# Two planned stages in place of one for the stacked queries and keys of a four-layer graph-attention kernel

## The chip, the cores and the metric

The kernel runs on one core of a Trainium2 chip. The metric is the device time of one execution in microseconds (us); lower is better. Three executions of the kernel before took 2033.56, 2040.36 and 2041.47 us, median 2040.36.

## The reference, cut to what matters

The input is `x`, 8 batch elements of 1024 nodes with 128 features in float32, and an adjacency matrix of 1024 by 1024. Four graph-attention layers follow one another. After each, the input of the layer is added and the sum is normalised.

```python
x = _layernorm(x + _L0_gnn_ref(...))   # 8 heads, leaky-relu scores, prior from adj
x = _layernorm(x + _L1_gnn_ref(...))   # 1 head, leaky-relu scores, relu
x = _layernorm(x + _L2_gnn_ref(...))   # 4 heads, softmax within chunks of 128 keys
x = _layernorm(x + _L3_gnn_ref(...))   # 4 heads, masked softmax over all keys
```

The change is in layers 2 and 3, whose core is this (layer 3; layer 2 clips the scores at -10 and 10, takes the softmax within each chunk and has an inner norm of its own):

```python
q = (x @ wq.T + bq).reshape(b, n, H, HD).transpose(0, 2, 1, 3)     # H = 4, HD = 32
k = (x @ wk.T + bk).reshape(b, n, H, HD).transpose(0, 2, 1, 3)
scores = jnp.einsum('bhnd,bhmd->bhnm', q, k) / jnp.sqrt(jnp.float32(HD))
scores = jnp.where(adj[None, None] == 0, -jnp.inf, scores)
attn = jnp.nan_to_num(jax.nn.softmax(scores, axis=-1), nan=0.0)
out = jnp.einsum('bhnm,bhmd->bhnd', attn, v)
```

## The kernel before, in words

**A pipeline over the batch.** The eight batch elements go through the four layers one behind the other, shifted by some 228 us of plan time (`SLOT`). While one element is in layer 2 or 3, the next is in layer 0 or 1, so TensorE, VectorE (DVE), ScalarE (ACT) and GpSimd (POOL) work on different layers at once.

**Stages and the planner.** The work is cut into stages such as `("mul", b, g, jt, q)`. `stages` (line 195 on) gives each one a due time and the stages that it needs. `in_turn` then simulates the five engines with the durations in `WORK`. A free engine takes, of the stages whose inputs are known, the one that is due first. The result of a stage is known after its `WORK` time and a tail; for a DMA stage it is known `LANDING` us after the stage ends. What comes out is one order of stages per engine (and the PSUM banks), and each engine runs its order from top to bottom, waiting on semaphores. The planner's numbers set the order alone, not the time on the chip. An engine that waits holds up everything behind it in its order. That goes for SP as well, whose queue carries nearly all DMAs of the kernel.

**Queries and keys of layers 2 and 3.** A projection `q` or `k` (line 1492) gives a PSUM tile of 128 x 1024. Stage `hi` (ACT, line 1029) writes its float16 part into `hilo`, stage `lo` (DVE, line 1332) the float16 rest. The scores want the parts of one head stacked over 96 partitions: `qs` holds high, high, low, and `ks` high, low, high. Moving data from one set of partitions to another takes a trip through a DRAM scratch tensor, `parts_d`. That is the stage `stack` of SP, for each layer, batch element and matrix:

- it waits until `lo` has freed the PSUM tile, and from the second element on until the first score of the element before is there;
- it stores `hilo` into `parts_d` (line 857, 512 KB);
- it waits for the last scores of the element before, which read the old `qs` and `ks` (line 861);
- it waits until its own store has landed (line 866);
- it issues three loads of 256 KB, one for each third of `qs` or `ks` (line 869).

There are 32 such stages: 2 layers, 8 elements, 2 matrices. The scores `sc` (PE lines 1522 and 1523) and, in layer 3, the row maxima `mx` (PE line 1506, DVE line 1350, ACT line 1041) wait for all six loads.

**What else SP carries.** In layer 0 a product on DVE (`mul`, line 1160) needs a tile `edges` (loaded by `edge`, line 807, two buffers) and a row tile `rho` (line 798, five buffers). A sum on PE follows (`gmm`, line 1429). For layer 3 SP also loads `absrow` (`abl`, line 828) and writes the row maxima into `qs` (`mrd`, line 878, `qs<-mrow`). `ld` and `st` load and store `x` (lines 840 and 850).

**The other names in the rows below.** `vals` (DVE line 1340) are the values of layers 2 and 3 with their bias, and `H` (DVE line 1170) is the normalised result of layer 0.

Of the kernel before, what the change touches and what calls it, by code (L numbers as in the profile page):

```python
# [16 lines left out]
NT = 8  # L17
# [40 lines left out]
    "dve": dict(mul=1.25, hn=1.0, xadd=1.12, xadd1=1.26, stat=2.25, gam=4.34, norm=2.15, top=1.4, tau=1.28, dm=0.4,  # L58
                vp=0.7, top1=1.3, dm1=0.25, vm1=0.65, l1=1.35, lo=1.2, vb=1.13, mxr=1.17, mrl=0.2, mto=0.1, mu=0.62, absn=0.6, abs8=0.65, eps=0.67, edm=1.2, lw=3.0),
    "pool": dict(clip=1.15, ad=1.35, res=2.35),  # L60
    "sp": dict(gx=0.5, rowd=0.5, rho=0.5, edge=0.5, adjn=0.5, absd=0.5, abl=0.5, ld=0.5, st=0.5, stack=1.0, mrd=0.5,
               eds=0.5, loads=3.0),
}
TAIL = {"pe": 0.18, "act": 0.11, "dve": 0.09, "pool": 0.05, "sp": 0.0}
LANDING = dict(adjt=8.0, eds=3.5, loads=6.0, gx=4.0, rowd=2.5, rho=5.5, edge=4.0, adjn=4.0, absd=3.0, abl=3.0, ld=4.5, st=3.5, stack=8.0, mrd=2.5)


def width(stage):
# [124 lines left out]
def stages(B, seq):  # L193
# [4 lines left out]
    def step(t, stage, *inputs):  # L198
        due[stage] = t
        after[stage] = [s for s in inputs if s is not None]  # L200
# [16 lines left out]
    def project(t, layer, b):  # L217
        x = ("xtc", layer, b)
        use(t, ("xt", layer, b), x, ("norm", b, 4 if layer == 3 else layer - 1), ("lw",))
        step(t + 2.0, x, ("xt", layer, b), *seq.xT_freed_by(layer, b))  # L220
        if layer == 1:
            use(t + 4.0, ("bc", b, 0), ("top1", b, 0), x)
            use(t + 6.0, ("bc", b, 1), ("rho1", b), x)
            step(t + 6.0, ("top1", b, 0), ("bc", b, 0), when(b, "dm1", b - 1, 1))
            step(t + 7.0, ("top1", b, 1), ("bc", b, 1), ("top1", b, 0))
            step(t + 8.0, ("rho1", b), ("top1", b, 1), seq.row_freed_by(("rho1", b)), when(b, "l1", b - 1, 7))
            for half in range(2):
                t1 = t + 9.0 + 4.0 * half
                use(t1, ("val1", b, half), ("vm1", b, half), x)
                step(t1 + 1.0, ("dm1", b, half), ("val1", b, half), ("top1", b, 0))  # L230
                step(t1 + 2.0, ("wg1", b, half), ("dm1", b, half), ("top1", b, 1), when(b, "l1mm", b - 1, 7))
                step(t1 + 3.0, ("vm1", b, half), ("wg1", b, half), seq.u3_freed_by("vm1", b))
            return
        older = seq.parts_before(layer, b)
        for i, m in enumerate("qk"):
            t1 = t + 4.0 + 4.0 * i
            use(t1, (m, layer, b), ("lo", layer, b, i), x)
            step(t1 + 1.0, ("hi", layer, b, i), (m, layer, b), when(older, "stack", *(older or ()), i), when(not older, "mul", 0, 1, NT - 1, 3),
                 when(not older, "eds", NT - 1))
            step(t1 + 2.0, ("lo", layer, b, i), ("hi", layer, b, i))  # L240
            step(t1 + 3.0, ("stack", layer, b, i), ("lo", layer, b, i),
                 *(("sc", layer, b - 1, 2 * NT - 1, h) for h in range(4) if b))
        use(t + 12.0, ("v", layer, b), ("vb", layer, b), x)
        step(t + 13.0, ("vb", layer, b), ("v", layer, b), when(b, "av", layer, b - 1, 2 * NT - 1))
# [252 lines left out]
def build(nc, x, xT_in, adj, adjT, w0, a0s, a0d, beta0, wo0, w1, a1, w2, b2, gamma2, beta2, w3, b3, out):  # L497
# [34 lines left out]
    with ctx:  # L532
# [232 lines left out]
        def _(sp):  # L765
# [6 lines left out]
            for stage in order["sp"]:  # L772
                name, key = stage[0], stage[1:]
                if name == "gx":
                    b, = key
# [17 lines left out]
                elif name == "rho":  # L793
                    b, h = key
                    sp.wait_ge(s_rowd, 16 * (b + 1))
                    if seq.row_freed_by(stage):
                        sp.wait_ge(*row_freed(stage))
                    sp.dma_start(rho_buf(stage), rows_d[b % 2, h:h + 1, :].broadcast_to([P, N]))\
                        .then_inc(row_loaded(b, h)[0], 16)
                elif name == "edge":  # L800
                    b, g, jt = key
                    sp.wait_ge(s_adjT[jt], 32)
                    i = edge_no[key] % EDGES
                    older = seq.edge_before(key)
                    if older:
                        sp.wait_ge(s_mul, nth[("mul", *older, 3)])
                    sp.dma_start(edges[:, i, :], edge_d[jt, :, :]).then_inc(s_edge[i], 16)
                elif name == "adjn":
                    it, = key
                    sp.wait_ge(s_ed, NT)  # L810
                    if it >= 2:
                        sp.wait_ge(s_absn, it - 1)
                    sp.dma_start(pair[:, 2 + it % 2, :].bitcast(I32), adj[it * P:(it + 1) * P, :]).then_inc(s_adjn[it % 2], 16)
                elif name == "absd":
                    it, = key
                    sp.wait_ge(s_absn, it + 1)
                    sp.dma_start(absent_d[it, :, :], absrow[:, it % 2, :]).then_inc(s_absd[it % 2], 16)
                elif name == "abl":
                    b, it = key
                    if b == 0:  # L820
                        sp.wait_ge(s_absd[0], 16 * (NT // 2))
                        sp.wait_ge(s_absd[1], 16 * (NT // 2))
                    i = absent_no[key] % 2
                    older = seq.absent_before(key)
                    if older:
                        for h in range(4):
                            sp.wait_ge(s_mxr, nth["mxr", *older, h])
                    sp.dma_start(absrow[:, i, :], absent_d[it, :, :]).then_inc(s_absl[i], 16)
                elif name == "ld":
                    b, s = key  # L830
                    for older in seq.x_freed_by(stage):
                        if older[0] == "st":
                            sp.wait_ge(*x_stored(*older[1:]))
                        elif older[0] == "xt":
                            sp.wait_ge(*filled(older))
                        else:
                            sp.wait_ge(s_gam, nth[older])
                    if s:
                        sp.wait_ge(*x_stored(b, {1: 0, 2: 1, 5: 1, 3: 4}[s]))
                    sp.dma_start(xb[X_OF[s]][:, :, :], nodes(xs_d if s else x, b)).then_inc(s_ld[X_OF[s]], 16)  # L840
                elif name == "st":
                    b, s = key
                    i = X_OF[s]
                    sp.wait_ge(s_norm, nth["norm", b, s])
                    if s == 1:
                        sp.wait_ge(*x_loaded(b, 1))
                    if s == 4:
                        sp.wait_ge(*x_loaded(b, 5))
                        sp.wait_ge(*x_loaded(b, 2))
                    sp.dma_start(nodes(out if s == 3 else xs_d, b), xb[i][:, :, :]).then_inc(s_st[i], 16)  # L850
                elif name == "stack":
                    l, b, m = key
                    src = ("q", "k")[m]
                    sp.wait_ge(*freed((src, l, b)))
                    if b:
                        sp.wait_ge(*filled(("sc", l, b - 1, 0, 0)))
                    sp.dma_start(parts_d[l - 2, m, :, :, :, :].rearrange("c h d n -> (h d) c n"), hilo[:, m, :, :])\
                        .then_inc(s_part[m], 16)
                    if b:
                        for h in range(4):  # L860
                            sp.wait_ge(*filled(("sc", l, b - 1, 2 * NT - 1, h)))
                    else:
                        sp.wait_ge(s_mul, nth["mul", 0, 1, NT - 1, 3])
                        for t in FIRST_IN[l, m]:
                            sp.wait_ge(s_adjT[t], 32)
                    sp.wait_ge(s_part[m], 16 * parts[l, b])
                    dst = (qs, ks)[m][l]
                    for r, part in enumerate(((0, 0, 1), (0, 1, 0))[m]):
                        sp.dma_start(dst[r * HD:(r + 1) * HD, :, :],
                                     parts_d[l - 2, m, part, :, :, :].rearrange("h d n -> d h n")).then_inc(s_stack[l], 16)  # L870
                elif name == "mrd":
                    b, = key
                    sp.wait_ge(*freed(("mt", b)))
                    if b:
                        for h in range(4):
                            sp.wait_ge(*filled(("sc", 3, b - 1, 2 * NT - 1, h)))
                    for k in range(2):
                        sp.dma_start(qs[3][ROWS + k:ROWS + k + 1, :, :].rearrange("p h (t i) -> p (h t) i", i=P), mrow[:, k, :])\
                            .then_inc(s_mr, 16)
# [725 lines left out]
```

## Time and profile before

| What | Value |
|---|---|
| Median of three executions | 2040.36 us |
| Profiled execution, its own time | 2041.39 us |
| Its span | 2039.6 us |
| TensorE matmul busy | 1731.8 us (85%) |
| VectorE busy | 1619.6 us (79%) |
| ScalarE busy | 1172.0 us (57%) |
| GpSimd busy | 547.1 us (27%) |
| Mean granted TensorE clock | 0.937 of full |
| DMA | 211.43 MB, mean 104 GB/s |

The profile is of one execution. The span runs from its first to its last instruction on the core. Busy time is the time in which an engine executes; an engine that waits is not busy. PE stands for TensorE, DVE for VectorE, ACT for ScalarE, POOL for GpSimd, and SPq for the queue of SyncE, from which the DMAs are issued. A granted clock of 1.00 is TensorE's level of 2.4 GHz, 0.50 its level of 1.2 GHz.

### The profile page before, as it was taken

The numbers are of one execution on the slowest core, as the hardware profiler recorded it, in microseconds if no ns is written. First come the engines' busy times: TensorE is split into PE (matmuls) and PEld (weight loads), VectorE is DVE, ScalarE is ACT, GpSimd is POOL, SyncE is SP. The second block draws the span as 40 slices with busy tenths as digits, with TensorE's granted clock in tenths as the row PEclk, the third lists the DMA queues.
The fourth block names the chain that finished last, engine by engine and source line by source line (L and its number), as shares of the span: only waits on it lengthen the run. The fifth ranks groups of instructions, "written<-read, shape, count | busy, mean of one in ns | idle before, by whom it ended". The sixth has DMA issues, their size and how long they took to land.

```text
span 2039.6 us, 30547 instructions
## 1 busy us (share of the span) xinstructions
PE 1731.8 (85%) x10360; PEld 671.2 (33%) x10360; DVE 1619.6 (79%) x2819; ACT 1172.0 (57%) x2115; POOL 547.1 (27%) x405
## 2 busy tenths in 40 slices
PE   4566779868989989898989989998989898988877
PEld 1124225323423334332423333332433343322312
DVE  7998798898999789878989799878987776265361
ACT  5011234426665766457655766457655776698585
POOL 0000354412340244104330245004330333154000
PEclk9777879978999999999999999999999999999959
DMA  9242531443244413551154413452152303210210
GB/s 309 86 140 83 176 120 57 145 144 100 68 140 131 137 55 100 154 166 58 68 155 143 128 37 108 145 156 63 53 155 94 99 16 94 73 47 17 74 40 11
DMA packets 142649, 211.43 MB, mean 104 GB/s; under 512 B 9824, under 2 KB 86112, under 8 KB 142496
## 3 DMA queue, kind: packets, MB, share of 16 engines
q1 hardware_dynamic: 141344, 205.29, 33.2%
q10 hardware_dynamic: 1152, 4.19, 0.5%
q8 instruction: 84, 1.38, 0.3%
q14 instruction: 69, 0.57, 0.1%
HBM read 169.22 MB, written 40.11 MB: 103 GB/s over the span
## 4 chain that ended last, share of the span: by engine, by line
PE 48%; DVE 24%; issue 9%; ACT 8%; DMA 7%; POOL 2%; SPq 1%; DVEq 0%; ACTq 0%; POOLq 0%
DVE ring L1160 10%; PE psX L1522 8%; PE psX L1548 8%; PE psX L1429 8%; PE psX L1523 7%; ACT psX L1041 5%; PE psX L1530 3%; PE psX L1484 3%; DVE psX L1350 3%; DMA parts_d<-hilo 3%; ACT pair L1065 2%; DMA ks<-parts_d 2%; PE psX L1506 2%; DMA edges<-edge_d 2%; PE psX L1492 2%
## 5 line engine op out<-in xcount | busy, mean ns | idle before, releaser
L1065 ACT ACTIVATE pair<-psX 128x512 f32<-128x512 f32 x1024 | 547.3, 600 | 288.6 <-PE psX L1523 288.0
L1160 DVE SCALAR_TENSOR_TENSOR ring<-rho,cj,edges 128x1024 f32<-128x1024 f32 x448 | 602.2, 1389 | 48.2 <-DMA edges<-edge_d 21.8
L903 POOL TENSOR_SCALAR pair<-pair 128x1024 f32<-128x1024 f32 x256 | 320.0, 1254 | 692.8 <-ACT pair L1065 692.5
L1522 PE MATMUL psX<-qs,ks 96*128 96x512 f16 (+1 forms) x1024 | 397.8, 388 | 60.9 <-DVE chunk L1378 16.1
L1523 PE MATMUL psX<-absent,identb 128*128 128x512 fp8e4 x1024 | 394.7, 385 | 0.0
L1429 PE MATMUL psX<-ring,vp 128*32 128x512 f32 x2048 | 290.8, 691 | 80.4 <-DVE ring L1160 72.4
L1350 DVE CUSTOM_DVE_ANT_0 psX<-psX,absrow 128x1024 f32<-128x1024 f32 x256 | 309.4, 1236 | 43.4 <-PE psX L1506 43.3
L1041 ACT ACTIVATE psX<-psX,mcol 128x1024 f32<-128x1024 f32 x256 | 279.1, 1090 | 97.4 <-DVE mcol L1350 96.6
L1548 PE MATMUL psX<-pair,vals 128*32 128x512 f32 x2048 | 275.5, 609 | 4.2 <-ACT den_log L1076 2.0
L1522 PEld LDWEIGHTS psX<-qs,ks 96*128 96x128 f16 (+1 forms) x1024 | 100.5, 98 | 431.0 <-issue 203.3
L913 POOL TENSOR_TENSOR U<-U,chunk 128x512 f32<-128x512 f32 x112 | 163.9, 1463 | 224.0 <-DVE chunk L1378 223.2
L1506 PE MATMUL psX<-ks,qs 96*128 96x512 f16 x512 | 165.8, 418 | 44.8 <-DMA ks<-parts_d 19.7
L1530 PE MATMUL psX<-pair,ones 128*32 128x512 f32 x1024 | 142.0, 629 | 33.5 <-POOL pair L903 22.4
L920 POOL TENSOR_TENSOR xb<-xb,bo 128x1024 f32<-128x1024 f32 x16 | 43.3, 2705 | 442.5 <-DMA xb<-xs_d 442.5
L1429 PEld LDWEIGHTS psX<-ring,vp 128*32 128x32 f32 x2048 | 59.4, 119 | 255.8 <-DVE ring L1160 123.5
L1484 PE MATMUL psX<-U,ring 128*128 128x129 f32 x1024 | 126.6, 279 | 5.1 <-DVE ring L1325 4.2
L1484 PEld LDWEIGHTS psX<-U,ring 128*128 128x128 f32 x1024 | 124.3, 194 | 20.0 <-issue 8.7
L1076 ACT ACTIVATE den_log<-psX,consts 128x512 f32<-128x512 f32 x128 | 87.8, 686 | 71.4 <-PE psX L1530 70.5
L1523 PEld LDWEIGHTS psX<-absent,identb 128*128 128x128 bf16 x1024 | 101.6, 99 | 69.9 <-issue 6.8
L1325 DVE SCALAR_TENSOR_TENSOR ring<-rho,cj,present 128x512 f32<-128x512 f32 x128 | 104.0, 859 | 1.3 <-PE psX L1484 1.3
L1225 DVE TENSOR_SCALAR xb<-xb,mv,rstd 128x128 f32<-128x128 f32 x256 | 89.9, 423 | 8.7 <-ACT rstd L995 8.7
L1378 DVE TENSOR_TENSOR chunk<-psX,rden 128x512 f32<-128x512 f32 x112 | 76.4, 682 | 24.6 <-PE psX L1548 13.0
(143 smaller groups left out, 1525.7 us busy)
## 6 DMA issues: line engine op xcount, KB each, us to landing
edges<-edge_d SPq DMA_DIRECT2D x112, 512.0 KB, 3.4
rho<-rows_d SPq DMA_DIRECT2D x64, 512.0 KB, 4.8
absrow<-absent_d SPq DMA_DIRECT2D x64, 256.0 KB, 2.6
xb<-xs_d SPq DMA_DIRECT2D x32, 512.0 KB, 4.1
parts_d<-hilo SPq DMA_DIRECT2D x32, 512.0 KB, 5.0
xs_d<-xb SPq DMA_DIRECT2D x24, 512.0 KB, 3.2
qs<-parts_d SPq DMA_DIRECT2D x48, 256.0 KB, 3.9
ks<-parts_d SPq DMA_DIRECT2D x48, 256.0 KB, 4.0
```

The costliest lines, as they stand in the source:

```text
L903: nc.gpsimd.tensor_scalar(tile, tile, math.exp(CLIP), math.exp(-CLIP), ALU.min, ALU.max).then_inc(s_clip, 1)
L1041: nc.scalar.activation(slot(use), slot(use), ACT.Exp, bias=mcol[:, col:col + 1], scale=-1.0, accum_out=mden[:, col:col + 1]).then_inc(free ...
L1065: nc.scalar.activation(pair[:, 2 * (m % 2) + h // 2, (h % 2) * HALF:(h % 2 + 1) * HALF], slot(use), ACT.Exp)\
L1160: nc.vector.scalar_tensor_tensor(g_buf(stage), rho_buf(("rho", b, h)), cj[:, b % 2, jt, h:h + 1], edge, ALU.max, ALU.mult).then_inc(s_mul, 1)
L1350: nc.vector.tensor_tensor_reduce(slot(use), slot(use), absrow[:, a % 2, :], -1.0, HIGHEST_MIN, ALU.add, ALU.min, mcol[:, h * NT + it:h * N ...
L1429: ins = mm(o[q * 32:(q + 1) * 32, i * HALF:(i + 1) * HALF], vp32[g][:, 17 * (4 * jt + q):17 * (4 * jt + q) + 32], g_buf(("mul", b, g, jt, ...
L1484: ins = mm(o[:, i * 2 * P:i * 2 * P + P + 1], tile[:, a * HALF + i * P:a * HALF + (i + 1) * P], vals1[:, j + a, :], start=(j + a == 0 and ...
L1506: ins = mm(o[:, c * HALF:(c + 1) * HALF], qs[3][0:ROWS, h, it * P:(it + 1) * P], ks[3][0:ROWS, h, c * HALF:(c + 1) * HALF], start=True, st ...
L1522: mm(o, ks[l][0:n_rows, h, jt * P:(jt + 1) * P], qs[l][0:n_rows, h, cols], start=True, stop=False)
L1523: mm(o, identb[:, :], absent[:, jt, cols], start=False, stop=True).then_inc(s_xw, 1)
L1530: ins = mm(o[h * 32:(h + 1) * 32, :], ones[:, 0:HD], pair[:, 2 * m + h // 2, (h % 2) * HALF:(h % 2 + 1) * HALF], start=True, stop=True)
L1548: ins = mm(o[h * 32:(h + 1) * 32, :], vals[l][:, jt, h * HD:(h + 1) * HD], pair[:, 2 * m + h // 2, (h % 2) * HALF:(h % 2 + 1) * HALF], sta ...
```

## The change

The stage `stack` is cut in two. The new stage `part` waits for `lo`, and for the first score of the element before, and stores `hilo`. What is left of `stack` waits for the last scores of the element before and for the landing of the store, and issues the three loads. In the plan a `part` takes 0.5 us of SP and lands after 5.5; a `stack` takes 1.4 instead of 1.0 and lands after 3.8 instead of 8.0. The plan's time for `mrd` goes from 0.5 to 1.2. Stage `hi` of the next use of `hilo` now follows the `part` in the plan. The waits and DMAs in the SP program are the same ones.

```diff
--- before.py
+++ after.py
@@ -58,11 +58,11 @@
     "dve": dict(mul=1.25, hn=1.0, xadd=1.12, xadd1=1.26, stat=2.25, gam=4.34, norm=2.15, top=1.4, tau=1.28, dm=0.4,
                 vp=0.7, top1=1.3, dm1=0.25, vm1=0.65, l1=1.35, lo=1.2, vb=1.13, mxr=1.17, mrl=0.2, mto=0.1, mu=0.62, absn=0.6, abs8=0.65, eps=0.67, edm=1.2, lw=3.0),
     "pool": dict(clip=1.15, ad=1.35, res=2.35),
-    "sp": dict(gx=0.5, rowd=0.5, rho=0.5, edge=0.5, adjn=0.5, absd=0.5, abl=0.5, ld=0.5, st=0.5, stack=1.0, mrd=0.5,
+    "sp": dict(gx=0.5, rowd=0.5, rho=0.5, edge=0.5, adjn=0.5, absd=0.5, abl=0.5, ld=0.5, st=0.5, part=0.5, stack=1.4, mrd=1.2,
                eds=0.5, loads=3.0),
 }
 TAIL = {"pe": 0.18, "act": 0.11, "dve": 0.09, "pool": 0.05, "sp": 0.0}
-LANDING = dict(adjt=8.0, eds=3.5, loads=6.0, gx=4.0, rowd=2.5, rho=5.5, edge=4.0, adjn=4.0, absd=3.0, abl=3.0, ld=4.5, st=3.5, stack=8.0, mrd=2.5)
+LANDING = dict(adjt=8.0, eds=3.5, loads=6.0, gx=4.0, rowd=2.5, rho=5.5, edge=4.0, adjn=4.0, absd=3.0, abl=3.0, ld=4.5, st=3.5, part=5.5, stack=3.8, mrd=2.5)
 
 
 def width(stage):
@@ -235,10 +235,11 @@
         for i, m in enumerate("qk"):
             t1 = t + 4.0 + 4.0 * i
             use(t1, (m, layer, b), ("lo", layer, b, i), x)
-            step(t1 + 1.0, ("hi", layer, b, i), (m, layer, b), when(older, "stack", *(older or ()), i), when(not older, "mul", 0, 1, NT - 1, 3),
+            step(t1 + 1.0, ("hi", layer, b, i), (m, layer, b), when(older, "part", *(older or ()), i), when(not older, "mul", 0, 1, NT - 1, 3),
                  when(not older, "eds", NT - 1))
             step(t1 + 2.0, ("lo", layer, b, i), ("hi", layer, b, i))
-            step(t1 + 3.0, ("stack", layer, b, i), ("lo", layer, b, i),
+            step(t1 + 3.0, ("part", layer, b, i), ("lo", layer, b, i), when(b, "sc", layer, b - 1, 0, 0))
+            step(t1 + 3.0, ("stack", layer, b, i), ("part", layer, b, i),
                  *(("sc", layer, b - 1, 2 * NT - 1, h) for h in range(4) if b))
         use(t + 12.0, ("v", layer, b), ("vb", layer, b), x)
         step(t + 13.0, ("vb", layer, b), ("v", layer, b), when(b, "av", layer, b - 1, 2 * NT - 1))
@@ -848,14 +849,15 @@
                         sp.wait_ge(*x_loaded(b, 5))
                         sp.wait_ge(*x_loaded(b, 2))
                     sp.dma_start(nodes(out if s == 3 else xs_d, b), xb[i][:, :, :]).then_inc(s_st[i], 16)
-                elif name == "stack":
+                elif name == "part":
                     l, b, m = key
-                    src = ("q", "k")[m]
-                    sp.wait_ge(*freed((src, l, b)))
+                    sp.wait_ge(*freed((("q", "k")[m], l, b)))
                     if b:
                         sp.wait_ge(*filled(("sc", l, b - 1, 0, 0)))
                     sp.dma_start(parts_d[l - 2, m, :, :, :, :].rearrange("c h d n -> (h d) c n"), hilo[:, m, :, :])\
                         .then_inc(s_part[m], 16)
+                elif name == "stack":
+                    l, b, m = key
                     if b:
                         for h in range(4):
                             sp.wait_ge(*filled(("sc", l, b - 1, 2 * NT - 1, h)))
```

## Rows read from the trace of the kernel before

**Rows 1.** The page's busy times: us, share of the span, instructions.

```profile
PE 1731.8 (85%) x10360; PEld 671.2 (33%) x10360; DVE 1619.6 (79%) x2819; ACT 1172.0 (57%) x2115; POOL 547.1 (27%) x405
```

**Rows 2.** The page's chain that ended last, by line.

```profile
DVE ring L1160 10%; PE psX L1522 8%; PE psX L1548 8%; PE psX L1429 8%; PE psX L1523 7%; ACT psX L1041 5%; PE psX L1530 3%; PE psX L1484 3%; DVE psX L1350 3%; DMA parts_d<-hilo 3%; ACT pair L1065 2%; DMA ks<-parts_d 2%; PE psX L1506 2%; DMA edges<-edge_d 2%; PE psX L1492 2%
```

**Rows 3.** The page's DMA issues: count, KB each, median us from issue to landing.

```profile
edges<-edge_d SPq DMA_DIRECT2D x112, 512.0 KB, 3.4
rho<-rows_d SPq DMA_DIRECT2D x64, 512.0 KB, 4.8
...
parts_d<-hilo SPq DMA_DIRECT2D x32, 512.0 KB, 5.0
...
ks<-parts_d SPq DMA_DIRECT2D x48, 256.0 KB, 4.0
```

**Rows 4.** Waits of the SP queue: us in total, times, longest us.

```profile
SPq L866 <- DMA parts_d<-hilo: 120.3, 25, 6.7
```

**Rows 5.** Waits of the other engines for DMAs, whole span, same columns.

```profile
DVE ring L1160 <- DMA edges<-edge_d: 21.8, 6, 5.7
...
PE psX L1506 <- DMA ks<-parts_d: 19.7, 8, 7.4
...
DVE ring L1160 <- DMA rho<-rows_d: 11.1, 2, 10.3
...
PE psX L1522 <- DMA ks<-parts_d: 8.2, 2, 4.8
...
PE psX L1522 <- DMA qs<-mrow: 7.0, 2, 3.8
```

**Rows 6.** Timeline of SP: start us, us, queue line DMA.

```profile
222.34 0.85 SPq L798 DMA_DIRECT2D rho<-rows_d  x2
...
821.15 0.38 SPq L857 DMA_DIRECT2D parts_d<-hilo  x1
...
828.04 1.27 SPq L869 DMA_DIRECT2D qs<-parts_d  x3
829.40 0.38 SPq L807 DMA_DIRECT2D edges<-edge_d  x1
```

**Rows 7.** Timeline of DVE, idle us before the instruction and releaser in brackets.

```profile
229.40 3.26 DVE L1160 SCALAR_TENSOR_TENSOR ring<-rho,cj,edges 128x1024 f32<-128x1024 f32 x2 [10.26 <-DMA rho<-rows_d]
...
835.53 1.28 DVE L1160 SCALAR_TENSOR_TENSOR ring<-rho,cj,edges 128x1024 f32<-128x1024 f32 x1 [5.72 <-DMA edges<-edge_d]
...
1517.65 2.48 DVE L1160 SCALAR_TENSOR_TENSOR ring<-rho,cj,edges 128x1024 f32<-128x1024 f32 x2 [2.89 <-DMA edges<-edge_d]
```

**Rows 8.** Timeline of PE.

```profile
401.78 0.44 PE L1522 MATMUL psX<-qs,ks 96*128 96x512 f16 x1 [4.76 <-DMA ks<-parts_d]
...
838.00 0.39 PE L1522 MATMUL psX<-qs,ks 98*128 98x512 f16 x1 [3.85 <-DVE vals L1340]
...
840.18 3.64 PE L1429 MATMUL psX<-ring,vp 128*32 128x512 f32 x16 [1.09 <-DVE H L1170]
...
1933.83 16.48 PE L1506 MATMUL psX<-ks,qs 96*128 96x512 f16 x30 [7.37 <-DMA ks<-parts_d]
```

**Rows 9.** Stretches: start:end, us; busy of PE, PEld, DVE, ACT, POOL; PEclk, DMA share, GB/s.

```profile
829.00:834.00 5.00, 5.00 (x41) 3.48 (x39) 0.81 (x2) 0.77 (x2) 1.26 (x1) 1.00 0.96 225
...
839.00:845.00 6.00, 4.91 (x25) 0.99 (x24) 5.83 (x22) 1.24 (x4) 0.00 (x0) 0.50 0.66 165
...
905.00:920.00 15.00, 13.76 (x97) 7.29 (x95) 7.21 (x22) 8.97 (x18) 4.12 (x4) 1.00 0.65 176
```

**Rows 10.** Timeline of SP, the last stack stages.

```profile
1898.86 0.38 SPq L857 DMA_DIRECT2D parts_d<-hilo  x1
...
1921.01 1.28 SPq L869 DMA_DIRECT2D qs<-parts_d  x3
1922.39 0.38 SPq L857 DMA_DIRECT2D parts_d<-hilo  x1
1928.09 1.26 SPq L869 DMA_DIRECT2D ks<-parts_d  x3
```

## The prediction

> **What bounds the kernel now.** I read the page's busy times first. TensorE is busy for 1731.8 us of the span of 2039.6 (85%), and that is the highest share of any engine [rows 1]. VectorE comes next, and from here on it matters where these two stand still at the same time. The chain that ended last holds two kinds of DMA that no bound of an engine explains: the store of the split queries and keys, `parts_d<-hilo`, and the stacked load, `ks<-parts_d`, together about 5% of the span, with `edges<-edge_d` at 2% behind them [rows 2]. A chain's share is no gain, because something else is only a little later; so I went on to what each engine waited for. Waits that this change can touch are these: VectorE for `edges` 21.8 us in 6 waits, TensorE for `ks` 19.7 in 8 and 8.2 in 2, VectorE for `rho` 11.1 in 2, TensorE for `qs<-mrow` 7.0 in 2 [rows 5]. Together 67.8 us, 3.3% of the span. The SP queue itself stood 120.3 us at line 866, the wait for a store of its own to land [rows 4].
>
> The timeline of SP shows how these hang together. At 821.15 SP issues the store of q, stands until it has landed, and issues the three loads at 828.04. Only then comes an edge tile, at 829.40, and after it the store of k [rows 6]. VectorE wanted that edge tile at 829.8 and got it at 835.53, 5.72 us late; TensorE then stood 3.85 us for `vals` and 1.09 for `H`, both VectorE's [rows 7, 8]. Behind the gap TensorE's granted clock is 0.50, its level of 1.2 GHz, over the 6 us from 839 to 845 [rows 9]. So in the middle of the kernel the stack stage hurts by what it holds up behind it on SP, and at the end of the kernel (and in layer 3) by its own length.
>
> **The change part by part.** No instruction is added or taken away: 32 stores, 96 loads, and every wait stays. Each of the 32 stack stages becomes a `part` (one wait or two, one DMA) and a `stack` (the waits for the last scores and the landing, three DMAs). The planner may now put other SP work, and the other matrix's part, between them. What it will put there follows from its rule: SP takes, of the stages whose inputs are known, the one due first, and a stack is known only 5.5 us (the new LANDING) after its part. An edge or rho load that used to be next behind the first stack fits into that gap, since its own input was known within about 1 us of the stack's start in the old order (the edge stands directly behind the q stack). I take it that it goes there.
>
> *The edge tiles, four batches.* The pattern at 829 comes four times, once in each batch from here to 1517. Four of the six edge waits are these: 5.7, 5.5, 5.5 and 2.9, the first and the last shown in [rows 7], 19.6 of the 21.8 us [rows 5]. The load goes out at about 821.9, as soon as the tile before it is used. One issued behind three loads in flight needed 6.1 us (829.40 to 835.53, [rows 6, 7]), so it lands by 828.0, before 829.8. The whole wait goes. What is late next is the sum on TensorE, which can start when it has done its own queue: the 4.9 us of its two gaps are inside the 5.7. With the gap, the slow clock goes: 4.91 us of busy time at half speed is 2.5 us at full [rows 9]. I count it three times of four, 7.5. Sum 27.1; bounds: nothing gained if the planner keeps the edge behind, 29.6 with every slow clock.
>
> *The rho row of batch 1.* VectorE stood 10.26 us until 229.40, since both rho loads went out at 222.34 when SP was through with k [rows 6, 7]. The first can go when its buffer is free. Its last user is the first of the four products that VectorE does before it stands from 219.1 (229.40 - 10.26) on, so about 215.5. With 4.8 us, the median landing [rows 3], and 1 to 2 for the two stores in flight it is there at 221 to 222: 7 us gained (5 to 9). The 3.4 us wait for `ks` in the same place (8.2 less 4.76) lies beside this one and isn't counted.
>
> *The keys themselves.* Where SP now sends store q, waits, three loads, store k, waits, three loads, it will send both stores and then six loads. At the end of the kernel: loads of q at 1921.01, store of k 1922.39, loads of k 1928.09, first use of `ks` at 1933.83 after a wait of 7.37 [rows 8, 10]. Afterwards both stores have long landed, since the store of q was at 1898.86 and k is split right behind q. Three loads (0.79 MB) take 4.9 us from the first issue (4.0 after the last, issued 0.86 later [rows 3]); at the 225 GB/s of [rows 9], with the DMA engines 96% busy, 3.5 of these are data and 1.4 lead. Six take 1.4 + 1.57 MB / 225 GB/s = 8.4 us, to 1929.4 instead of 1933.8: 4.4 gained of 7.4. The other seven waits for `ks` at line 1506 have 19.7 - 7.4 = 12.3 us in all [rows 5], 1.8 each, short against 4.4, and go. The wait of 4.76 at 401.78 goes too, 4.5 gained, as store k no longer queues behind the loads of q. Sum 4.4 + 12.3 + 4.5 = 21.2. The bounds are 4, if only the end gains, and all of these waits, 19.7 + 4.8 = 24.5.
>
> The Trainium skill, "DMA: Bandwidth & Descriptors", section on the anatomy of one DMA, fits 2.0 us plus bytes at 436 GB/s. By that the six loads would take 5.6 us and the end would gain 7.2, and the sum would be 2.8 us larger; the row with 225 GB/s at 96% busy speaks against it for rows of 2 KB.
>
> *The row maxima, `mrd`.* One of the two waits for `qs<-mrow`, 3.8 us of the 7.0 [rows 5], is at 1715, where `mrd` stands behind the q stack. It can go out while the store is in flight: 3.5 gained (0 to 3.8). The other, at 1978, has nothing of SP ahead of it and stays. That mrd is now planned at 1.2 and not 0.5 us of SP moves what is behind it by 0.7 in the plan, and costs nothing on the chip.
>
> *`hi` after `part`.* The old data's store, not its loads, frees `hilo`; the wait on the chip was for the store already. Nothing.
>
> Sum: 27.1 + 7 + 21.2 + 3.5 = 58.8 us. I don't take all of it. The orders of all engines are made anew from these durations, each engine works in order, and a gap that closes brings it to its next wait sooner; TensorE still has 1731.8 us of work and no more than 308 of idle time. I take three quarters, 44 us. The profiled execution took 2041.4 us, span 2039.6 and 1.8 around it, so 1997; the median of the three runs is 1.0 lower, and I leave that within the rounding.
>
> **The rivals.** *More comes than the waits (1965).* The keys of layer 3 come about 8 us earlier in every batch, since their parts can be stored long before the last scores of the batch before. If the plan uses this, VectorE's maxima start sooner, while it is idle for lack of them. For it: in one such stretch, 905 to 920, VectorE is busy for only 7.21 us of 15. Against it: TensorE is busy for 13.76 of the same 15 [rows 9]. Price: the full 58.8 and 2 us a batch, 75.
>
> *The waits only move (2036).* The planner leaves edge and rho where they were, or TensorE is bound in the middle of the kernel and the next wait takes over. Then the end alone gains, 4.4 us or so. For it: 85% busy; against it: the 3.85 and 1.09 us that TensorE stood [rows 8].
>
> *What is let in ahead holds the stacked loads up (2058).* Place: the stretch between part and stack. One load of 512 KB put there is 2.3 us of all DMA engines at 225 GB/s, in front of the six loads that scores and maxima wait for, and the plan has `ks` landed 6.6 us after the first of the six is issued (1.4 + 1.4 + 3.8), where I find 8.4. With one such load before each of the 16 pairs and all of it on the path it costs 37 us against a gain of 20 left at the ends: 17 slower. It decides from the point where `ks` lands later than now, 12.8 us behind the first of the loads of q [rows 8, 10]; with 8.4 there is room for almost two loads, which is why I hold it unlikely. The Trainium skill, same page, section on queues and completion order, says that each DMA engine takes the descriptors of one queue in ring order. By that rule this rival's mechanism is real: a load let in goes ahead in full; the edge load that needed 6.1 us behind three others, against a median of 3.4, agrees [rows 3, 6].
>
> **How the numbers follow.** Forecast (1997, own range 1975 to 2025) 0.62; more 0.12; the waits move 0.15; slower 0.11. A measurement of this kernel tells 0.5% from no change, some 10 us: faster is below 2030, slower above 2050. Faster: 0.60 + 0.12 + 0.03 = 0.75; same 0.02 + 0.12 + 0.02 = 0.16; slower 0.09. The range leaves out most of the rival above 2036 and half of the one below 1968.
>
> **What would show it.** Right: an edge or rho load between each q store and its loads; VectorE's waits for `edges` near 2 us and for `rho` near 3; the SP queue's 120 us at the store's landing halved; both stores within 4 us of each other, and six loads in one run; a last wait for `ks` of about 3 us. TensorE's busy time falls by 5 to 8 us for the clock alone. Wrong: the chain has a new large entry of `rho` or `ks`, the loads land more than 9 us after the first is issued, or TensorE's waits for VectorE grow by what the waits for DMA lose.

## The result and the profile after

The changed kernel takes 2021.84 us (median of five; 2017.55 to 2033.54), the kernel before on the same chip 2035.39. The ratio is 0.9927 with an interval of 0.9906 to 0.9947: 0.73% faster, some 15 us. I had forecast 44 us. The direction was right and the size three times too large. The time still lies inside the range that I gave the likeliest case (1975 to 2025), near its upper end. The profiled execution took 2021.18 us, its span is 2019.4.

The page's busy times, and the page's DMA issues (count, KB each, median us to landing) of the kernel after:

```profile
PE 1725.2 (85%) x10360; PEld 668.7 (33%) x10360; DVE 1632.0 (81%) x2819; ACT 1169.6 (58%) x2115; POOL 544.6 (27%) x405
...
parts_d<-hilo SPq DMA_DIRECT2D x32, 512.0 KB, 3.1
...
qs<-parts_d SPq DMA_DIRECT2D x48, 256.0 KB, 4.8
ks<-parts_d SPq DMA_DIRECT2D x48, 256.0 KB, 5.9
```

The median landing of a store falls from 5.0 us [rows 3] to 3.1, and the loads of the keys, now mostly the last of six in a run, take 5.9 instead of 4.0. TensorE's busy time fell by 6.6 us, as forecast (5 to 8). The SP queue's wait for the landing of its own store is nearly gone, from 120.3 us [rows 4] to 9.9. SP's waits in the kernel after, then those of the other engines for DMAs (us in total, times, longest us):

```profile
SPq L868 <- DMA parts_d<-hilo: 9.9, 5, 3.2
```

```profile
PE psX L1508 <- DMA ks<-parts_d: 21.5, 8, 4.2
...
PE psX L1524 <- DMA ks<-parts_d: 9.3, 2, 6.3
...
DVE ring L1162 <- DMA edges<-edge_d: 4.9, 2, 4.2
DVE ring L1162 <- DMA rho<-rows_d: 3.4, 1, 3.4
PE psX L1524 <- DMA qs<-mrow: 3.2, 1, 3.2
```

Against [rows 5] the reader is to see two things. The waits for edges, rho and mrow fell as forecast, from 21.8 to 4.9, 11.1 to 3.4 and 7.0 to 3.2. The waits for `ks` did not fall: 21.5 for 19.7, 9.3 for 8.2. Yet the keys do come sooner. SP's timeline of the same batch as in [rows 6], then its end:

```profile
809.28 0.37 SPq L857 DMA_DIRECT2D parts_d<-hilo  x1
...
815.84 0.33 SPq L808 DMA_DIRECT2D edges<-edge_d  x1
816.99 0.37 SPq L857 DMA_DIRECT2D parts_d<-hilo  x1
817.54 2.29 SPq L871 DMA_DIRECT2D qs<-parts_d  x3
822.52 1.25 SPq L871 DMA_DIRECT2D ks<-parts_d  x3
...
851.30 4.56 SPq L857 DMA_DIRECT2D parts_d<-hilo  x2
...
893.02 1.27 SPq L871 DMA_DIRECT2D qs<-parts_d  x3
894.47 1.25 SPq L871 DMA_DIRECT2D ks<-parts_d  x3
...
1902.39 1.27 SPq L871 DMA_DIRECT2D qs<-parts_d  x3
1904.14 1.26 SPq L871 DMA_DIRECT2D ks<-parts_d  x3
```

An edge load stands between store and loads, both stores of layer 3 go out 40 us before their loads, and the six loads go out in one run. All that happened as predicted. The keys whose loads go out at 893.02 and 894.47 are used from 902.06 on, and in the kernel before from 917.59 on:

```profile
917.59 1.02 PE L1506 MATMUL psX<-ks,qs 96*128 96x512 f16 x4 [1.24 <-DMA ks<-parts_d]
```

They come 15.5 us sooner. But TensorE, which then stood 1.24 us for them, now stands 2.25: it asks for them 16.5 us sooner, at 899.81 and not at 916.35. Of my signs of being wrong one shows as well: at the end the first use of `ks` is at 1911.99, 9.6 us after the first of the six loads, where I had set 9 us as the limit for their landing.

Where the lead goes can be read from the same instruction in both traces. VectorE's timeline at the values of layer 3, once a batch, first in the kernel before, then after:

```profile
682.85 1.23 DVE L1340 TENSOR_TENSOR vals<-psX,bv 128x1024 f32<-128x1024 f32 x1 [4.89 <-PE psX L1499]
...
1362.00 1.23 DVE L1340 TENSOR_TENSOR vals<-psX,bv 128x1024 f32<-128x1024 f32 x1 [4.89 <-PE psX L1499]
```

```profile
671.75 1.23 DVE L1342 TENSOR_TENSOR vals<-psX,bv 128x1024 f32<-128x1024 f32 x1 [4.89 <-PE psX L1501]
...
897.18 1.23 DVE L1342 TENSOR_TENSOR vals<-psX,bv 128x1024 f32<-128x1024 f32 x1 [4.23 <-PE psX L1501]
...
1347.30 1.22 DVE L1342 TENSOR_TENSOR vals<-psX,bv 128x1024 f32<-128x1024 f32 x1 [4.23 <-PE psX L1501]
```

The lead is 11.1 us at the first and 14.7 at the last. Three whole edge waits lie between them, and I had 8 us for each; the lead grew by 3.6. The waits have closed, and a batch still takes some 225 us (897.18 - 671.75), where it took 226.4. So something in each batch takes back what SP gives.

### The profile page after: what moved, and what is told of

It is laid out like the page before. It is cut to its first block and busy times, and to the rows that moved or that the text cites. A ratio compares the mean times of both kernels' runs of the same rounds, so it can differ in the third digit from the quotient of the medians.

```text
span 2019.4 us, 30551 instructions
## 1 busy us (share of the span) xinstructions
PE 1725.2 (85%) x10360; PEld 668.7 (33%) x10360; DVE 1632.0 (81%) x2819; ACT 1169.6 (58%) x2115; POOL 544.6 (27%) x405
## 5 line engine op out<-in xcount | busy, mean ns | idle before, releaser
L905 POOL TENSOR_SCALAR pair<-pair 128x1024 f32<-128x1024 f32 x256 | 315.5, 1239 | 732.8 <-ACT pair L1067 732.4
L1431 PE MATMUL psX<-ring,vp 128*32 128x512 f32 x2048 | 285.4, 679 | 73.2 <-DVE ring L1162 69.9
L1508 PE MATMUL psX<-ks,qs 96*128 96x512 f16 x512 | 166.0, 419 | 51.0 <-DMA ks<-parts_d 21.5
L1327 DVE SCALAR_TENSOR_TENSOR ring<-rho,cj,present 128x512 f32<-128x512 f32 x128 | 108.7, 899 | 1.3 <-PE psX L1486 1.3
L1508 PEld LDWEIGHTS psX<-ks,qs 96*128 96x128 f16 x512 | 38.6, 100 | 180.4 <-ACT psX L1043 86.0
```

What stands on the lines that cost most here:

```text
L905: nc.gpsimd.tensor_scalar(tile, tile, math.exp(CLIP), math.exp(-CLIP), ALU.min, ALU.max).then_inc(s_clip, 1)
L1431: ins = mm(o[q * 32:(q + 1) * 32, i * HALF:(i + 1) * HALF], vp32[g][:, 17 * (4 * jt + q):17 * (4 * jt + q) + 32], g_buf(("mul", b, g, jt, ...
L1508: ins = mm(o[:, c * HALF:(c + 1) * HALF], qs[3][0:ROWS, h, it * P:(it + 1) * P], ks[3][0:ROWS, h, c * HALF:(c + 1) * HALF], start=True, st ...
```

## The experiments

Each kernel was timed beside the kernel before on the same chip. The chips differ from one experiment to the next, so I compare ratios, and turn them into us with 2040. The diffs are shortened and show what was changed in words of the code.

**The two halves of the change apart.** The changed plan makes a new order for SP, but also new orders for TensorE, VectorE, ScalarE and GpSimd and new PSUM banks (the parts of TensorE's output memory that the stages use). The first kernel has the old plan for these and the new one for SP, the second the reverse.

```diff
-    order, bank_of = stages(B, seq)
+    new, old = stages(B, seq), stages(B, seq, split=False)
+    order, bank_of = dict(old[0]), old[1]      # second kernel: new
+    order["sp"] = new[0]["sp"]                 # second kernel: old, part directly before its stack
```

> The orders and PSUM banks of TensorE, VectorE, ScalarE and GpSimd are those of the kernel before; SP's order is that of the changed kernel. Theory A (the closed waits are real gains, and the new orders of the compute engines gave most of them back): the lead over the kernel before grows by 5 to 8 us at each of the four edge waits and is kept, time 1985 to 2002. Theory B (the gain can't be had: behind each closed edge wait the compute engines are bound, whatever their order): time 2015 to 2028, like the changed kernel, with the lead growing at the stack and shrinking in the same slot.

> The reverse: compute engines' orders and banks of the changed kernel, SP's order of the kernel before (each store directly followed by its own three loads). Theory A: slower than the kernel before, 2045 to 2075, since it has the orders that cost time and not SP's gain. Theory B: within 10 us of the kernel before, 2025 to 2045.

Measured: the first kernel 1995.34 us, ratio 0.9782 (0.9742 to 0.9821), 44.5 us faster; the second 2088.24 us, 1.0227 (1.0187 to 1.0266), 46 us slower, more than I had for theory A. Theory B has fallen. With the new SP order the new compute orders, banks included, cost 0.9927 - 0.9782 = 1.45%, 30 us; with the old one 46 us. The change is two changes of opposite sign. DMA waits of the first kernel:

```profile
PE psX L1518 <- DMA ks<-parts_d: 9.1, 2, 5.4
...
PE psX L1534 <- DMA ks<-parts_d: 8.7, 2, 5.4
...
DVE ring L1172 <- DMA edges<-edge_d: 5.9, 4, 4.0
```

Here the waits for `ks` at the row maxima do fall, 19.7 to 9.1, and the lead at `vals` of layer 3, measured as above, grows from 8.9 to 31.7 us over the three batches. The second kernel has 43.4 us of waits for `ks`.

**What in the new orders costs.** TensorE's timeline around the first row maxima of batch 2. First the kernel with the old orders and the new SP order (L1573 is `wo`, the output product of layers 2 and 3; L1542 is `den`, the sums of the exponentials; L1534 a score; L1456 the transpose of `H` for the next batch's layer 0; L1560 `av`, the exponentials times the values; L1518 the row maxima):

```profile
894.65 1.95 PE L1573 MATMUL psX<-wo,U 128*128 128x128 f32 x16
896.53 1.06 PE L1542 MATMUL psX<-pair,ones 128*32 128x512 f32 x8
897.53 0.39 PE L1534 MATMUL psX<-qs,ks 96*128 96x512 f16 x1
...
898.85 1.03 PE L1456 MATMUL psX<-identf,H 128*128 128x128 f32 x8
899.81 1.07 PE L1560 MATMUL psX<-pair,vals 128*32 128x512 f32 x8
900.81 1.04 PE L1518 MATMUL psX<-ks,qs 96*128 96x512 f16 x4
```

Then the changed kernel (L1508 the row maxima, L1446 the transpose of `H`):

```profile
897.86 1.95 PE L1563 MATMUL psX<-wo,U 128*128 128x128 f32 x16
902.06 1.02 PE L1508 MATMUL psX<-ks,qs 96*128 96x512 f16 x4 [2.25 <-DMA ks<-parts_d]
903.01 1.45 PE L1532 MATMUL psX<-pair,ones 128*32 128x512 f32 x8
...
913.16 1.09 PE L1446 MATMUL psX<-identf,H 128*128 128x128 f32 x8
```

In the old order TensorE has 4.3 us of other work between `wo` and the maxima, and the keys arrive in that time. In the new order the maxima come at once, TensorE stands 2.25 us, and the work that was ahead of them is now behind. The transpose of `H` is 2.0 us before the first maximum in one order and 11.1 us behind it in the other. With it the next batch's chain through layer 1 starts late: the first `wout` product, the output of its layer 0, is at 910.1, 9.3 us behind the maximum, against 917.1, 15.0 us behind. VectorE, which the chain feeds, idles more. Stretches of 60 us from the first maximum on (start:end, us; busy of PE, PEld, DVE, ACT, POOL; clock, DMA share, GB/s), first with the old orders, then the changed kernel:

```profile
901.00:931.00 30.00, 26.47 (x143) 9.20 (x142) 26.27 (x62) 28.11 (x51) 11.80 (x11) 1.00 0.31 90
931.00:961.00 30.00, 25.76 (x165) 7.79 (x163) 26.94 (x41) 20.47 (x38) 14.75 (x11) 1.00 0.10 34
```

```profile
902.00:932.00 30.00, 27.39 (x151) 8.98 (x152) 25.09 (x74) 25.58 (x49) 10.69 (x11) 0.94 0.20 58
932.00:962.00 30.00, 27.00 (x148) 9.67 (x149) 23.86 (x36) 17.85 (x33) 13.07 (x10) 0.89 0.21 62
```

VectorE does 53.21 us of work in the first and 48.95 in the second. ScalarE does 48.58 against 43.43. TensorE's granted clock is below 1.00 in the second alone. In the 30 us that follow VectorE is busy for 29.96 in both, so it can't catch up. From the first row maximum of batch 2 to the last it takes 118.5 us with the old orders and 127.4 with the new ones, and 5 to 9 us more in each batch from 1 to 5 (the first batch is batch 0), some 35 in all. That is where the 30 us lie, far more than in the waits for keys themselves. That the late transpose is what makes the stretch longer is my reading of these rows; no kernel moves it alone. Part of the cost is the slower clock, and no run separates it: over the whole span TensorE is busy for 1725.2 us in the changed kernel and for 1711.6 in the one with the old orders, for the same 10360 matmuls.

**Is it the landing in the plan?** In the kernel before, layer 3's plan has the keys 1.0 + 1.0 + 8.0 = 10.0 us after the first stack stage begins; in the changed one 1.4 + 1.4 + 3.8 = 6.6. So I put the landing of `stack` at three other values, and tried the other number that the change touched, `mrd`.

```diff
-... mrd=1.2,        x4: mrd=0.5
-... stack=3.8, ...  x3: stack=5.5    x5: stack=7.2    x12: stack=9.0
```

> The changed kernel with the planned landing of the stacked loads at 5.5 us instead of 3.8, close to the median of 5.9 that its trace shows for the keys. If the orders are hurt because the plan has the keys there too early (TensorE waits 21.5 us for them in 8 places): those waits fall to under 12 us and the time to 2005 to 2015. If they are not what costs, the time stays at 2015 to 2030 while the waits fall all the same.

> The changed kernel with the planned time of mrd back at 0.5 us. My prediction costed this number at nothing: within 6 us of the changed kernel, 2016 to 2028. If the time moves by 10 us or more, the orders themselves are worth as much as the whole change, whatever their cause.

> The changed kernel with the planned landing of the stacked loads at 7.2 us, so that in layer 3 the plan has the keys 10 us after the first stack stage begins, as in the kernel before (1.4 + 1.4 + 7.2 against 1.0 + 1.0 + 8.0). Theory A1 (what the new orders cost comes from keys that the plan has 3.4 us too early): 1990 to 2002, at the level of the old orders with the new SP order. Theory A2 (any new plan is a draw, and the old orders were a lucky or a tuned one): anywhere from 2000 to 2035, with no row between 3.8, 5.5 and 7.2.

> The changed kernel with the stack's landing at 9.0 us, later than the chip's 8.3 us from the first issue to the last landing by 3.5. If too late costs as much as too early: 2000 to 2015. If the curve is flat beyond 7.2: 1988 to 1998.

| Planned landing of `stack`, us | Keys after the first stack stage begins, us | Time, us | Ratio (interval) | Wait for `ks` at the row maxima, us |
|---|---|---|---|---|
| 3.8 (the change) | 6.6 | 2021.84 | 0.9927 (0.9906 to 0.9947) | 21.5 |
| 5.5 | 8.3 | 2005.67 | 0.9828 (0.9791 to 0.9864) | 7.8 |
| 7.2 | 10.0 | 1992.43 | 0.9758 (0.9730 to 0.9785) | 4.5 |
| 9.0 | 11.8 | 2016.08 | 0.9875 (0.9855 to 0.9894) | 4.1 |

Four points lie on a curve with its floor near the old value; a mere draw, theory A2, would hardly give that. In layer 3 of the changed kernel it takes 9.0 to 10.4 us from the first of the six loads to the first use of the keys, which waits for them, in all batches but the first (902.06 less 893.02 is one, 1911.99 less 1902.39 another). The best of the four values is close to that. The expectation of the kernel with 9.0 speaks of 8.3 us on the chip; that was too low.

With 7.2, at the same place in batch 2, TensorE has the old sequence again: `den`, scores, the transpose of `H` and `av` stand between `wo` and the maxima, with no wait, and the maxima of the batch take 120.1 us.

```profile
891.24 1.95 PE L1563 MATMUL psX<-wo,U 128*128 128x128 f32 x16
...
895.43 1.03 PE L1446 MATMUL psX<-identf,H 128*128 128x128 f32 x8
...
897.39 1.04 PE L1508 MATMUL psX<-ks,qs 96*128 96x512 f16 x4
```

Too early costs waits and order. Too late costs order alone: at 9.0 TensorE hardly waits for keys, 4.1 us, its maxima of batch 2 take 119.8 us, and yet the time is 24 us up again, 1 us above what I had expected. What has grown there is TensorE's wait for GpSimd, which clips the exponentials of layer 2; first with 7.2, then with 9.0:

```profile
PE psX L1532 <- POOL pair L905: 25.2, 29, 2.4
```

```profile
PE psX L1532 <- POOL pair L905: 43.3, 43, 2.4
```

That these 18 us are the cost is likely, but no kernel changes them alone. The kernel with `mrd` at 0.5 took 2025.65, ratio 0.9926 (0.9900 to 0.9951), the same as the change.

**Which layer.** The landing of 7.2 us in one layer alone:

```diff
             done = idle_at[e] + LANDING.get(stage[0], SIGNAL + TAIL[e])
+            if stage[:2] == ("stack", 3):      # the other kernel: 2
+                done += 3.4
```

> The changed kernel with the landing of 7.2 us in layer 3 alone; layer 2 keeps 3.8. The lead is lost in the row maxima, which wait for layer 3's keys. A1: this alone gives what 7.2 in both layers gives, within 6 us. A2: some other value.

> The reverse: 7.2 us in layer 2 alone. A1: no gain over the changed kernel, 2015 to 2030, and TensorE's waits at the row maxima for ks stay near 20 us. A2: some other value.

Layer 3 alone: 1993.26 us, 0.9771 (0.9757 to 0.9786), the same as with both layers within the intervals. Layer 2 alone: 2015.85, 0.9880 (0.9863 to 0.9896), 10 us better than the change, with 19.9 us of waits for `ks` at the maxima. Nearly all of the cost goes with layer 3's number alone; the two gains, 32 and 10 us, don't add up to the 34 of both.

**Without the split.** The kernel before with this one number changed:

```diff
-... stack=8.0, ...
+... stack=4.6, ...
```

> The kernel before with one number changed: the planned landing of its undivided stack at 4.6 us instead of 8.0, so that the plan has the keys 6.6 us after the first stack stage begins, as the changed kernel's plan has in layer 3. A1: this alone is slower than the kernel before by 20 to 50 us (2055 to 2090), like the new compute orders with the old SP order, and TensorE waits over 35 us for ks at the row maxima. A2, or a cause in the split itself: within 12 us of the kernel before.

2081.68 us, ratio 1.0210 (1.0187 to 1.0233), 43 us slower, with no other edit. Its DMA waits:

```profile
PE psX L1506 <- DMA ks<-parts_d: 46.5, 8, 7.4
...
DVE ring L1160 <- DMA edges<-edge_d: 21.8, 5, 5.5
```

The wait for `ks` grew by 26.8 us against [rows 5], and the edge waits stayed. The row maxima of batch 2 take 126.7 us here, as in the changed kernel (127.4), and 118.3 in the kernel before. Together with the kernel at 7.2, which has the split and none of the loss, that settles it: what gave back most of the gain is the landing time of the loads in the plan, not the split.

**The two large terms of the sum, one at a time.** Old orders on all compute engines; of SP's order one thing is changed.

```diff
-stack q (store, wait, loads) | edge | stack k (store, wait, loads)
+store q | edge | loads q | store k | loads k      # x9, five places
+store q | store k | loads q | edge | loads k      # x10, all 16 pairs
```

> Old orders on all compute engines. Of SP's order only this is changed: where one edge load stands between the q stack and the k stack (five places), it goes between the store of q and its loads; the store of k still follows the loads of q. This is the first term of my sum alone, which I had at 27.1 us, and the lead of the old orders with the new SP order grew by 26 us at the four waits: ratio 0.984 to 0.989 (24 to 32 us faster), with the waits of VectorE for edges under 6 us. If the term is borne by the clock or the keys instead, under 15 us faster.

> Old orders on all compute engines. Of SP's order only this is changed: the store of k goes directly behind the store of q in all 16 pairs, ahead of the loads of q; the edge loads stay behind the loads of q. This is the term of the keys alone, which I had at 21.2 us: 12 to 24 us faster, TensorE's waits for ks down from 28 us to under 15, and the four edge waits still there (16 to 24 us in all).

Letting the edge in: 2016.26 us, 0.9869 (0.9849 to 0.9888), 26.7 us faster. The waits for edges fell from 21.8 to 3.3 us and those for `ks` stayed. That is 18.5 us, and the clock comes on top: the sum of layer 0 behind the closed gap takes 1.92 us in this kernel where it took 3.64 [rows 8], and the granted clock there is 1.00. Stores together: 2018.22, 0.9885 (0.9866 to 0.9903), 23.5 us faster. TensorE's timeline of the first at that sum, then the stretch of 5 us that begins with it (columns as in [rows 9]), then its waits:

```profile
833.84 1.92 PE L1454 MATMUL psX<-ring,vp 128*32 128x512 f32 x16
```

```profile
834.00:839.00 5.00, 5.00 (x36) 1.58 (x29) 4.97 (x24) 2.96 (x8) 0.00 (x0) 1.00 0.97 251
```

```profile
PE psX L1531 <- DMA ks<-parts_d: 20.2, 8, 6.8
...
DVE ring L1185 <- DMA edges<-edge_d: 3.3, 1, 3.3
```

Waits of the second, where the edge is still behind:

```profile
DVE ring L1184 <- DMA edges<-edge_d: 25.5, 5, 6.9
PE psX L1530 <- DMA ks<-parts_d: 10.1, 2, 5.5
...
DVE ring L1184 <- DMA rho<-rows_d: 7.6, 2, 6.5
...
PE psX L1546 <- DMA ks<-parts_d: 1.3, 2, 0.9
```

**A version better than both.** The landing of `stack` at 7.2 and that of `part` at 3.5, near the 3.1 of the trace.

```diff
-... part=5.5, stack=3.8, ...
+... part=3.5, stack=7.2, ...
```

> The changed kernel with the stack's landing at 7.2 us and the part's at 3.5, close to the median of 3.1 in its trace. If a plan with truer numbers is better: 1980 to 1990, faster than with 5.5 and 7.2 (1992). If what counts is only that the keys are not there too early in the plan: layer 2's keys come 2 us earlier in it, 1988 to 2005.

1988.66 us, 0.9737 (0.9720 to 0.9754): 2.6% faster than the kernel before and the fastest median of all. Its interval overlaps that of the kernel with 5.5 and 7.2, so the part's number may be worth nothing, and the two expectations, which overlap too, are not told apart.

## Why the prediction was wrong in size, step by step

**The edges: right.** 27.1 us were forecast; alone the term is 26.7. In the timeline the load went out at 815.84 and VectorE did not wait. The clock's part, for which I had 7.5 us, was not measured by itself; beside the waits' 18.5 some 8 are left for it.

**The keys: right in size with the old orders, in part by luck.** 21.2 were forecast and 23.5 measured. I had all of it as waits for `ks`. Those fell by 16.5 us, from 19.7 + 8.2 to 10.1 + 1.3, and the other DMA waits grew by 1.7 in all. TensorE's busy time fell by 8.7 us, from 1731.8 to 1723.1, which this term had at nothing. I was also too quick with the six loads: at the end the first went out at 1902.39 and the maxima began at 1911.99, 9.6 us later where I had 8.4, and the wait there is 4.16 us where I had 3.0. The fit in the Trainium skill, "DMA: Bandwidth & Descriptors", section on the anatomy of one DMA, gives an estimate of 5.6 us for the six, which is further from the measured 9.6; the page has measured it for single DMAs that GpSimd issues, and these are issued by SP.

**The rho row of batch 1: mis-sized.** In the changed kernel VectorE got it at 223.61 instead of 229.40, and then stood for the edge behind it:

```profile
223.61 1.28 DVE L1162 SCALAR_TENSOR_TENSOR ring<-rho,cj,edges 128x1024 f32<-128x1024 f32 x1 [3.39 <-DMA rho<-rows_d]
...
231.28 20.31 DVE L1162 SCALAR_TENSOR_TENSOR ring<-rho,cj,edges 128x1024 f32<-128x1024 f32 x13 [4.20 <-DMA edges<-edge_d]
```

Together 7.6 us of 10.3 are still waited: the term is 2.7 and not 7. I had looked at the one load that ended the wait and not at the next in the same queue.

**mrd: right.** 3.8 of 7.0 us of waits went. Its number in the plan costs nothing: 2025.65 us at 0.5, with the same ratio.

**The cut of a quarter: right in its sum, by luck.** 44 us were left, and the new SP order with the old compute orders gives 44.5. The two large terms alone add up to 50, so they overlap by 6 us or more. I had not cut for an overlap of terms: the quarter was to pay for the new orders too, and those cost 30 us on top.

**The step that failed** is the reason that I gave for that cut: "The orders of all engines are made anew from these durations", for which I paid with the same quarter. I treated the new LANDING as if it moved SP's stages alone. It says when everything that needs `qs` and `ks` may be planned, on TensorE above all, and in layer 3 it went from 10.0 to 6.6 us where the chip took 9.0 to 10.4. I had 6.6 and my own 8.4 side by side in the last rival, and priced there a contention of DMAs instead of an order that is too early. Planned some 3 us too early in each batch, the keys cost 30 us, where my sum had no term for them. What the loads let in cost by themselves was not measured; the kernel with all of them in place is the one at 1995.

Of the rivals, "the waits only move" (2036) named what the profile shows, a next wait in place of the old; its reason, that TensorE is bound there, is refuted by the kernel at 1995 us, which does the same work in the old compute orders. "More comes" was not met. "What is let in ahead holds the loads up" was not met as a loss: that kernel is 44.5 us faster than the one before.

What stays open: which stage in the new orders costs most, how much of the 30 us is the clock, and whether the wait for GpSimd is the whole cost at 9.0 us.

## What to carry to other kernels

A number in a planner that stands for a transfer moves every engine that waits for it, so an edit that makes SP quicker and one that changes a landing are two experiments: keep the old orders of the compute engines and change SP's alone, and the reverse. Where engines that work in order wait for a load, put other work ahead of its first user for as long as the load really takes. A user placed too early costs its own wait and delays the work that used to be ahead of it; here 3 us too early cost 30 us, and some 2 us too late 24. Before a stage is split, list what stands behind it in its queue: here more than half of the gain, 26.7 of 44.5 us, was a load of another batch that had to wait for a store's landing.

## What the runs showed of the hardware that I had not expected

A store of 512 KB landed in 2.8 us with nothing in flight ahead of it (the one at 1898.86 [rows 10]) and in 5.0 behind three loads of 256 KB (the one at 906.66 in the kernel before). The median over the kernel fell from 5.0 to 3.1 us with the change. That is not for the store's place ahead of its own loads: where all stores go ahead of their loads but both stand right before them, as in the second of the last pair of kernels, the median stays at 5.0. In the changed kernel layer 3's stores go out long before, with little in flight (3.2 and 2.8 us for the two from 851.30 on), while the one at 816.99, behind an edge and a rho load, still took 5.5. The loads took 3.9 and 4.0 us in the median when they came in threes, and 4.8 and 5.9 in the changed kernel. TensorE's busy time went from 1731.8 to 1714.2 us in the profiled executions when the edges alone were let in, for the same 10360 matmuls. The clock behind four gaps explains some 10 us of that by my estimate (2.5 each, from [rows 9]); where the rest comes from I don't know, since the mean granted clock over the span hardly moved (0.937 and 0.938).
